# The second output projection's bias moved from the closing stage into the attention, on GpSimd

## The chip, the cores and the metric

The kernel runs on one core of a Trainium2 chip. The metric is the device time of one execution in microseconds (us), the median of three runs of the kernel before. The core's engines are TensorE (PE in the profile, its weight loads PEld), VectorE (DVE), ScalarE (ACT), GpSimd (POOL) and the queues of SyncE (SP), which issues DMAs. The engines run independently and meet only at semaphores.

## The reference

A block of two attention layers, each followed by the same mixture of experts, over 4 sequences of 1024 tokens with 128 features, all float32:

```python
x = x + attn_a(layernorm(x))     # 16 heads of 8, causal, projections with low-rank additions, no bias
x = x + ffn(layernorm(x))        # 8 experts of 128-512-128, the best two of each token
x = x + attn_b(layernorm(x))     # 16 heads of 8, causal, keys and values from a latent; biases bq, bkd, bku, bo
x = x + ffn(layernorm(x))
```

The last line of `attn_b` is `return out @ Wo + bo`: this `bo`, 128 numbers that are added to every token, is what the change is about. `attn_a` ends in a projection without a bias.

## The kernel before

Tokens lie on the 128 partitions, as 32 tiles of 128 tokens; `x[:, t, :]` is tile t. The program is a row of blocks with a barrier of all engines between them: `project` (layer norm, queries, keys, values), `attention`, `close_attention` (output projection, residual, next layer norm, router), `route`, `experts`, then the same once more for layer b, and `close`. Names that begin with `aa_` and `oa_` belong to attention and closing of layer a, `ab_` and `ob_` to those of layer b. Both layers run the same two functions; in layer a `bo` is None.

**attention** goes through 16 groups (4 heads of one sequence each). A group has 12 units of 128 keys by up to 512 queries, in the order `UNITS`; the work of each engine at each unit is written out by hand in `BODY` and turned into `ORDER`. PE makes scores into `ab_st`, ACT exponentiates them into `ab_prob` (L772), PE multiplies by the values into `ab_pv` (L881). Beside it PE makes the score products of the next group once more into the three banks of `ab_ring`, where DVE takes the row maxima (L942). PE can't write a bank of the ring until DVE has read it. GpSimd has three duties: it masks the diagonal of eight units with `affine_select` (L736: units 0 to 3 and 8 to 11), it copies the next group's values (`values`, L698, ahead of unit 6), and it cuts the joined maxima into three parts (`cut_max`, L706 to L712, at units 0 and 6). At units 4 to 7 there is no masking. Group 0 and group 15 are written out; the 14 between run as a loop of 7 turns, one odd and one even group per turn.

**close_attention** works in 8 chunks of four tiles. For chunk n, PE multiplies by `wo` into `ob_o` (L1003); DVE adds the bank to x (L1059), then takes mean and variance (`norm.begin`, L206 to L222); GpSimd takes the inverse root by three Newton steps, 12 small operations (`norm.root`, L232 to L238), and normalizes one tile of the four (`norm.help`, L248); DVE normalizes the other three (`norm.finish`, L248); PE transposes (L267), ACT copies, PE makes the router's logits (L1015), and DVE takes the best two (L1043 to L1051). PE and DVE work on several chunks in turn: PE on projection n, transposes n-2 and logits n-3. In layer b GpSimd also adds `bo`, tile by tile (L1029), four tiles ahead of each `norm.root`, and DVE's residual add of chunk n waits until `4 * n + 4` of these are done.

The last sequence's softmax sums come late: in this stage SP fetches them, DVE inverts them (L564), SP stores the inverse (L568), loads the attention rows (L573) and the spread inverse into the space of `xn` (L579), and at n == 3 GpSimd multiplies the last two chunks' rows by it (L585).

Of the kernel before, what the change touches and what calls it, by code (L numbers as in the profile page):

```python
# [5 lines left out]
ALU = mybir.AluOpType  # L6
# [7 lines left out]
P = 128  # L14
D = 128
# [12 lines left out]
GROUPS = B * (H // HG)  # L28
# [116 lines left out]
ORDER = plan()  # L145
# [4 lines left out]
def skipped(item, first, last):  # L150

    what, x, y = item
    return (first and what == "copy" and y == 1) or (
        last and (what == "maxima" or (what in ("parts", "turn") and y == 1)))
# [430 lines left out]
        engine.tensor_tensor(self.cT[:, cols], self.cT[:, cols], self.spread[:, cols], ALU.mult).then_inc(self.scaled, 1)  # L585


def attention(nc, tag, v_sb, results, k, loaded, later, later_in, spent):

# [3 lines left out]
    with ExitStack() as ctx:  # L595
        sb = lambda n, s, d: ctx.enter_context(nc.sbuf_tensor(f"{tag}_{n}", s, d))
        ps = lambda n, s: ctx.enter_context(nc.psum_tensor(f"{tag}_{n}", s, F32))
        sem = lambda n: ctx.enter_context(nc.semaphore(f"{tag}_{n}"))
# [17 lines left out]
        ways_set, m_loaded = sem("ways_set"), sem("m_loaded")  # L616
        st_ready, st_free, sel_done, pv_done = sem("st_ready"), sem("st_free"), sem("sel_done"), sem("pv_done")
        o_copied = results.o_copied
        block = ctx.enter_context(nc.Block())

        def groups(eng, body):


            body(0, 0, 0, True, False)
            with eng.Fori(0, GROUPS // 2 - 1) as i:
                body(2 * i + 1, i, 1, False, False)
                body(2 * i + 2, i + 1, 0, False, False)
            body(GROUPS - 1, GROUPS // 2 - 1, 1, False, True)
# [60 lines left out]
        @block.gpsimd  # L689
        def _(pool):  # L690

            for s in spent:
                nc.gpsimd.sem_clear(s)
            spent[:] = [v_set, ring_ready, ring_free, joined, chain, cut_done, ways_set, m_loaded, st_ready, st_free,
                        sel_done, pv_done]

            def values(g, par):
                nc.gpsimd.tensor_copy(v[par][:, :, :, 0:HD],  # L698
                                      v_sb[:, g, :, :].rearrange("p t (h d) -> p t h d", d=HD)).then_inc(v_set, 1)

            def cut_max(n, half):


                parts = cut[half]
                pool.wait_ge(joined, n + 1)
                nc.gpsimd.tensor_tensor(parts[:, :, 0, :], mx[half][:], zero[:], ALU.add).then_inc(chain, 1)  # L706
                pool.wait_ge(chain, 3 * n + 1)
                nc.gpsimd.tensor_tensor(rest[:], mx[half][:], parts[:, :, 0, :], ALU.subtract).then_inc(chain, 1)
                pool.wait_ge(chain, 3 * n + 2)
                nc.gpsimd.tensor_tensor(parts[:, :, 1, :], rest[:], zero[:], ALU.add).then_inc(chain, 1)  # L710
                pool.wait_ge(chain, 3 * n + 3)
                nc.gpsimd.tensor_tensor(parts[:, :, 2, :], rest[:], parts[:, :, 1, :], ALU.subtract).then_inc(cut_done, 1)  # L712

            fill = pool.alloc_register(f"{tag}_fill")
            pool.reg_mov(fill, 0)
            nc.gpsimd.memset(zero[:], 0.0)
            values(0, 0)
            pool.wait_ge(v_set, 1)
            cut_max(0, 0)

            def body(g, nth, par, first, last):
                base = use_base(g)
                for u, (c, j) in enumerate(UNITS):
                    if u == 6 and not last:

                        if not first:
                            pool.wait_ge(pv_done, NU * g)
                        values(g + 1, 1 - par)
                    for what, x, y in ORDER[u]:
                        if what == "parts" and not skipped((what, x, y), first, last):  # L730
                            cut_max(2 * (g + y) + x, x)
                    if j >= 4 * c:
                        pool.wait_ge(st_free, base + use_at("scores", (u, SLOTS - 1), last) + 1)
                        pool.reg_mul(fill, fill, 2)
                        diag = prob[u % PBUF][:, :, 0:P]
                        nc.gpsimd.affine_select(out=diag, in_=diag, compare_op=ALU.is_ge, fill=fill, base=0,  # L736
                                                pattern=[[0, HG], [1, P]], channel_multiplier=-1
                                                ).then_inc(sel_done, 1)

            groups(pool, body)  # L740

        @block.scalar
        def _(act):
# [231 lines left out]
            groups(dve, body)  # L975


def close_attention(nc, tag, results, x, xn, xnT, xn_dram, wo, bo, router, top, at, ident, one_and_half):

    N = TILES // 4  # L980
    with ExitStack() as ctx:
        sem = lambda n: ctx.enter_context(nc.semaphore(f"{tag}_{n}"))
# [2 lines left out]
        logit_bank = [ctx.enter_context(nc.psum_tensor(f"{tag}_logits{i}", [P, 4, E_N], F32)) for i in range(2)]  # L985
        logits = ctx.enter_context(nc.sbuf_tensor(f"{tag}_logits", [P, TILES, E_N], F32))
        norm = Norm(nc, ctx, tag, x, xn, xnT, ident, one_and_half)
        made, added, biased = sem("made"), sem("added"), sem("biased")
        logits_made, logits_got, tops, at_done, xn_out = (sem("logits_made"), sem("logits_got"), sem("tops"),
                                                          sem("at_done"), sem("xn_out"))  # L990
        block = ctx.enter_context(nc.Block())
# [32 lines left out]
        @block.gpsimd  # L1024
        def _(pool):
            for n in range(N + 1):
                if bo is not None and n < N:
                    for t in range(4 * n, 4 * n + 4):
                        nc.gpsimd.tensor_tensor(x[:, t, :], x[:, t, :], bo[:], ALU.add).then_inc(biased, 1)  # L1029
                if n >= 1:  # L1030
                    norm.root(pool, n - 1)
                    norm.help(pool, n - 1)
                if n == 3:
                    for last in (N - 2, N - 1):
                        results.scale(pool, nc.gpsimd, last)

        @block.vector
        def _(dve):
            def top_of(c, i):

                if i == 0:
                    dve.wait_ge(logits_made, c + 1)
                    nc.vector.tensor_copy(logits[:, 4 * c:4 * c + 4, :], logit_bank[c % 2][:]).then_inc(logits_got, 1)  # L1043
                elif i < 5:
                    t = 4 * c + i - 1
                    dve.wait_ge(logits_got, c + 1)
                    nc.vector.max(top[:, t, :], logits[:, t, :]).then_inc(tops, 1)
                elif i < 9:
                    t = 4 * c + i - 5
                    dve.wait_ge(tops, t + 1)  # L1050
                    nc.vector.max_index(at[:, t, :], top[:, t, :], logits[:, t, :]).then_inc(at_done, 1)  # L1051

            for n in range(N + LAGGING):
                if n < N:
                    dve.wait_ge(made, n + 1)
                    if bo is not None:
                        dve.wait_ge(biased, 4 * n + 4)
                    xs = x[:, 4 * n:4 * n + 4, :]
                    nc.vector.tensor_tensor(xs, o_bank[n % 2][:].rearrange("p (i d) -> p i d", d=D), xs,  # L1059
                                            ALU.add).then_inc(added, 1)  # L1060
                    dve.wait_ge(added, n + 1)

                    norm.begin(dve, n)
                if 0 <= n - LAGGING < N:
                    for i in range(9):
                        top_of(n - LAGGING, i)
                if 0 <= n - 1 < N:
                    norm.finish(dve, n - 1)
                if n == 1:
                    results.invert(dve, B - 1, B)  # L1070
# [358 lines left out]
def hybrid_block(nc, a, out):  # L1429

    with ExitStack() as ctx:
# [153 lines left out]
        with nc.sbuf_tensor("v_sb", [P, GROUPS, QB, HG * HD], F32) as v_sb:  # L1585
            project(nc, "pa", x, xn, xnT, ident, one_and_half, x_in, None, v_sb, consts, loaded[0],
                    wA["q"][:], wA["k"][:], wA["v"][:], None, None, None, None, spent)
            attention(nc, "aa", v_sb, results[0], consts, loaded[0], later, later_in, spent)
        close_attention(nc, "oa", results[0], x, xn, xnT, xn_dram, wA["o"][:], None, router[:], top, at, ident,
                        one_and_half)  # L1590
        route(nc, "ra", top, at, consts, gate, take, give, tile_expert)
        experts(nc, "ea", xn_dram, y_dram, take, give, tile_expert, w1, w2, ident, gathered, put, 0)
        with nc.sbuf_tensor("v_sb2", [P, GROUPS, QB, HG * HD], F32) as v_sb:
            project(nc, "pb", x, xn, xnT, ident, one_and_half, None, (gate, y_dram), v_sb, consts, loaded[1],
                    b_wq[:], b_wku[:, 0:D], b_wku[:, D:2 * D], b_bq[:, 0:1], b_bk[:, 0:1], b_bv, {"wkd": b_wkd, "bkd": b_bkd}, spent)
            attention(nc, "ab", v_sb, results[1], consts, loaded[1], [], later_in, spent)
        close_attention(nc, "ob", results[1], x, xn, xnT, xn_dram, b_wo[:], b_bo, router[:], top, at, ident, one_and_half)
        route(nc, "rb", top, at, consts, gate, take, give, tile_expert)
        experts(nc, "eb", xn_dram, y_dram, take, give, tile_expert, w1, w2, ident, gathered, put, 1)
        close(nc, x, gate, y_dram, out)  # L1600
# [35 lines left out]
```

## Time and profile before

| | us |
|---|---|
| median of 3 runs (1684.28 to 1686.11) | 1685.37 |
| the profiled execution: its own time | 1688.23 |
| its span, first to last instruction | 1686.5 |
| PE busy, share of the span | 1383.3 (82%) |
| DVE busy | 1093.1 (65%) |
| ACT busy | 866.6 (51%) |
| GpSimd busy | 712.1 (42%) |
| closing stage of layer a, from its first matmul to the first instruction of `route` | 49.62 |
| closing stage of layer b, the same | 57.76 |

The shares are averages over stages that have different limits, so the closing and the attention are read as stretches of their own. A row of the timeline gives start, length, engine, line, operation, output and inputs; a row with "x4" merges four instructions; the time in brackets is how long the engine sat idle before it, and what it waited for.

### The profile page before, as it was taken

The page shows a single profiled execution, that of the slowest core. Times are in us where ns is not written, and L with a number is a line of the kernel's source. Part 1 is how long each engine was busy: PE and PEld are TensorE (multiplying, and loading weights), DVE is VectorE, ACT ScalarE, POOL GpSimd, SP SyncE. Part 2 cuts the span into 40 slices and gives each one's busy share as a digit, 9 for nine tenths or more (in the row PEclk, how much of TensorE's full clock was granted, in tenths as well). Part 3 has the DMA queues.
Part 4 walks back from the last instruction along what each step waited for, and adds up shares of the span by engine and source line. Part 5 has one row for each costly group of instructions (what it writes and reads, how often), then busy time and mean ns, then how long its engine had stood idle before and what let it go on. Part 6 is the DMA issues. An engine that isn't in the chain of part 4 may idle for free. (4 is left out here: it accounts for less than half of the span.)

```text
span 1686.5 us, 40321 instructions
## 1 busy us (share of the span) xinstructions
PE 1383.3 (82%) x12204; PEld 760.6 (45%) x12205; DVE 1093.1 (65%) x2447; ACT 866.6 (51%) x1382; POOL 712.1 (42%) x1373
## 2 busy tenths in 40 slices
PE   4459999999997659889475899999999956598982
PEld 2213433334332538777332343433433335387771
DVE  6468898888883862222373888888888736622223
ACT  2307777777776013333243377777777730233333
POOL 6502322223222627777564122322322236377774
PEclk9859999999999659999776699999999985599996
DMA  4952222222214201111368122221212141011116
GB/s 133 312 198 78 78 62 68 69 65 64 72 58 105 65 17 48 50 52 50 85 229 289 33 72 68 62 75 57 73 62 68 48 126 49 10 51 51 50 50 163
DMA packets 146064, 143.87 MB, mean 85 GB/s; under 512 B 21136, under 2 KB 130896, under 8 KB 145744
## 3 DMA queue, kind: packets, MB, share of 16 engines
q1 hardware_dynamic: 135952, 123.89, 23.9%
q0 software_dynamic: 9216, 18.89, 4.0%
q8 instruction: 29, 0.48, 0.1%
q10 hardware_dynamic: 832, 0.33, 0.1%
q14 instruction: 35, 0.29, 0.1%
HBM read 71.47 MB, written 70.78 MB: 84 GB/s over the span
## 5 line engine op out<-in xcount | busy, mean ns | idle before, releaser
L942 DVE TENSOR_REDUCE aa_ways<-aa_ring 128x1 f32<-128x512 f32 (+2 forms) x576 | 363.0, 685 | 46.2 <-PE aa_ring L803 20.8
L942 DVE TENSOR_REDUCE ab_ways<-ab_ring 128x1 f32<-128x512 f32 (+2 forms) x576 | 363.0, 685 | 46.1 <-PE ab_ring L803 20.8
L772 ACT ACTIVATE aa_prob<-aa_st 128x1024 f32<-128x1024 f32 (+3 forms) x384 | 294.8, 808 | 85.8 <-PE aa_st L863 82.2
L772 ACT ACTIVATE ab_prob<-ab_st 128x1024 f32<-128x1024 f32 (+3 forms) x384 | 294.8, 808 | 84.6 <-PE ab_st L863 81.0
L736 POOL TENSOR_SCALAR_AFFINE_SELECT aa_prob<-aa_prob 128x512 f32<-128x512 f32 x128 | 81.2, 634 | 293.5 <-ACT aa_prob L772 293.5
L736 POOL TENSOR_SCALAR_AFFINE_SELECT ab_prob<-ab_prob 128x512 f32<-128x512 f32 x128 | 81.2, 634 | 293.3 <-ACT ab_prob L772 293.3
L881 PE MATMUL ab_pv<-ab_prob,v 128*32 128x512 f32 (+3 forms) x1536 | 157.1, 497 | 1.4 <-POOL ab_prob L736 0.9
L881 PE MATMUL aa_pv<-aa_prob,v 128*32 128x512 f32 (+3 forms) x1536 | 157.0, 497 | 1.4 <-POOL aa_prob L736 0.9
L859 PE MATMUL ab_st<-qL,kL 48*128 48x512 bf16 (+3 forms) x768 | 135.1, 330 | 6.0 <-ACT ab_mrow L756 4.1
L859 PE MATMUL aa_st<-qL,kL 48*128 48x512 bf16 (+3 forms) x768 | 135.0, 330 | 6.0 <-ACT aa_mrow L756 4.1
L863 PE MATMUL ab_st<-qS,kS 48*128 48x512 bf16 (+3 forms) x768 | 133.5, 326 | 0.0
L863 PE MATMUL aa_st<-qS,kS 48*128 48x512 bf16 (+3 forms) x768 | 133.4, 326 | 0.0
L1355 DVE TENSOR_SCALAR eb_w1e<-w 128x512 f32 x72 | 31.6, 439 | 112.2 <-PE eb_h L1315 106.9
L1355 DVE TENSOR_SCALAR ea_w1e<-w 128x512 f32 x72 | 30.9, 429 | 111.3 <-PE ea_h L1315 109.5
L1370 ACT ACTIVATE ea_hs<-ea_h 128x512 f32<-128x512 f32 x72 | 43.0, 597 | 96.4 <-PE ea_h L1315 96.4
L1370 ACT ACTIVATE eb_hs<-eb_h 128x512 f32<-128x512 f32 x72 | 43.0, 597 | 95.9 <-PE eb_h L1315 95.9
L1284 POOL DMA_INDIRECT ea_xg<-xn_rows,take x72 | 72.7, 1009 | 30.5 <-issue 21.6
L1284 POOL DMA_INDIRECT eb_xg<-xn_rows,take x72 | 72.2, 1002 | 30.5 <-issue 21.6
L1324 PE MATMUL ea_y<-w,ea_hs 128*128 x576 | 82.7, 287 | 0.0
L1315 PE MATMUL ea_h<-ea_xT,ea_w1e 128*128 128x128 f32 x576 | 82.6, 287 | 0.0
L1315 PE MATMUL eb_h<-eb_xT,eb_w1e 128*128 128x128 f32 x576 | 82.6, 287 | 0.0
L1324 PE MATMUL eb_y<-w,eb_hs 128*128 x576 | 82.2, 286 | 0.0
(323 smaller groups left out, 2485.9 us busy)
## 6 DMA issues: line engine op xcount, KB each, us to landing
qL<-qL_parts SPq DMA_DIRECT2D x128, 96.0 KB
kL<-kL_parts SPq DMA_DIRECT2D x128, 96.0 KB
attention_rows<-aa_oT SPq DMA_DIRECT2D x32, 256.0 KB, 2.0
attention_rows<-ab_oT SPq DMA_DIRECT2D x32, 256.0 KB, 2.0
qS<-qS_parts SPq DMA_DIRECT2D x128, 48.0 KB
kS<-kS_parts SPq DMA_DIRECT2D x128, 48.0 KB
w<-in_w SPq DMA_DIRECT2D x2, 2048.0 KB, 11.9
xnT<-attention_rows SPq DMA_DIRECT2D x8, 512.0 KB, 6.6
```

The source lines that it names most:

```text
L736: nc.gpsimd.affine_select(out=diag, in_=diag, compare_op=ALU.is_ge, fill=fill, base=0, pattern=[[0, HG], [1, P]], channel_multiplier=-1).t ...
L772: nc.scalar.activation(prob[u % PBUF][:, ROWG * x:ROWG * (x + 1), 0:n], st[bank][:, :, 0:n], ACT.Exp, scale=SCALE).then_inc(st_free, 1)
L859: nc.tensor.matmul(st[bank][:, r, 0:n], kL[par][rows, s, keys], qL[par][rows, c, s, queries], start=True, stop=False, skip_group_check=True)
L863: last = nc.tensor.matmul(st[bank][:, r, 0:n], kS[par][rows, s, keys], qS[par][rows, c, s, queries], start=False, stop=True, skip_group_ch ...
L881: made = nc.tensor.matmul(pv[VW * h:VW * (h + 1), off:off + n], v[par][:, j, h, :], prob[w % PBUF][:, h, 0:n], start=(j == 0), stop=True, ...
L942: nc.vector.tensor_reduce(dst, src, AX.X, ALU.max).then_inc(ring_free, 1)
L1284: pool.indirect_dma_start(xg[t % UNROLL][:], None, xn_dram, bass.IndirectOffsetOnAxis(take[:, t:t + 1], 0)).then_inc(gathered[t % UNROLL], 16)
L1315: last = nc.tensor.matmul(h_bank[r % 2][:, f * P:(f + 1) * P], w1e[r % 2][:, f * P:(f + 1) * P], xT[r % 2][:], start=True, stop=True)
L1324: last = nc.tensor.matmul(y_bank[r % 2][:, 0:D], hs[r % 2][:, f, :], w2[:, bass.ds(e, 1), f, :], start=(f == 0), stop=(f == FC - 1))
L1355: nc.vector.tensor_scalar(w1e[r % 2][:], w1[:, bass.ds(e, 1), :].rearrange("p e f -> p (e f)"), 1.0, None, ALU.mult).then_inc(w1_ready, 1)
L1370: nc.scalar.activation(hs[r % 2][:].rearrange("p f s -> p (f s)"), h_bank[r % 2][:], ACT.Gelu).then_inc(h_ready, 1)
```

## The change

The 32 additions of `bo` in the closing of layer b go, and so does DVE's wait for them. In the attention of layer b GpSimd adds `bo` to four tiles of x in one instruction at unit 7 of every even group: eight instructions of 128x512, with the bias read broadcast over the four tiles. At its end GpSimd waits until all eight have been counted. A loop variable is renamed, as x is now an argument. Layer a computes as before.

```diff
@@ attention, GpSimd
-                    for what, x, y in ORDER[u]:
-                        if what == "parts" and not skipped((what, x, y), first, last):
-                            cut_max(2 * (g + y) + x, x)
+                    for what, half, y in ORDER[u]:
+                        if what == "parts" and not skipped((what, half, y), first, last):
+                            cut_max(2 * (g + y) + half, half)
+                    if u == 7 and par == 0 and bo is not None:
+                        tiles = x[:].rearrange("p (n t) d -> p n t d", t=4)[:, nth, :, :]
+                        nc.gpsimd.tensor_tensor(tiles, tiles, bo[:].unsqueeze(1).broadcast_to([P, 4, D]),
+                                                ALU.add).then_inc(biased, 1)
...
             groups(pool, body)
+            if bo is not None:
+                pool.wait_ge(biased, GROUPS // 2)
@@ close_attention, GpSimd
             for n in range(N + 1):
-                if bo is not None and n < N:
-                    for t in range(4 * n, 4 * n + 4):
-                        nc.gpsimd.tensor_tensor(x[:, t, :], x[:, t, :], bo[:], ALU.add).then_inc(biased, 1)
                 if n >= 1:
                     norm.root(pool, n - 1)
@@ close_attention, DVE
                     dve.wait_ge(made, n + 1)
-                    if bo is not None:
-                        dve.wait_ge(biased, 4 * n + 4)
@@ hybrid_block, layer b
-            attention(nc, "ab", v_sb, results[1], consts, loaded[1], [], later_in, spent)
-        close_attention(nc, "ob", results[1], x, xn, xnT, xn_dram, b_wo[:], b_bo, router[:], top, at, ident, one_and_half)
+            attention(nc, "ab", v_sb, results[1], consts, loaded[1], [], later_in, spent, x, b_bo)
+        close_attention(nc, "ob", results[1], x, xn, xnT, xn_dram, b_wo[:], router[:], top, at, ident, one_and_half)
```

GpSimd's program in the attention of layer b, the even group inside the loop, from the end of the cut at unit 6 to the first masking of unit 8, before (lines of the kernel before):

```order
L710 TENSOR_TENSOR ab_cut<-ab_rest,ab_zero 128x2x8
L711 REGISTER_ALU
L712 TENSOR_TENSOR ab_cut<-ab_rest,ab_cut 128x2x8
L733 REGISTER_ALU
L734 REGISTER_ALU
L736 AFFINE_SELECT ab_prob<-ab_prob 128x4x128
```

and the same place in the changed kernel, whose lines are numbered three to seven higher here:

```order
L713 TENSOR_TENSOR ab_cut<-ab_rest,ab_zero 128x2x8
L714 REGISTER_ALU
L715 TENSOR_TENSOR ab_cut<-ab_rest,ab_cut 128x2x8
L737 ISA
L737 TENSOR_TENSOR x<-x,b_bo 128x512
L740 REGISTER_ALU
L741 REGISTER_ALU
L743 AFFINE_SELECT ab_prob<-ab_prob 128x4x128
```

One addition of four tiles, and an instruction that sets its address, now stand between the last part of the cut and the first masking; in group 0 the addition stands there too, without the address.

GpSimd's program in the closing of layer b, around the two multiplications of the attention rows (L585), before:

```order
L238 TENSOR_TENSOR ob_rstd<-ob_rstd,ob_w 128x4
L248 TENSOR_SCALAR xn<-x,ob_mv,ob_rstd 128x128
L585 TENSOR_TENSOR xnT<-xnT,xn 128x512 x2
L1029 TENSOR_TENSOR x<-x,b_bo 128x128 x4
L232 TENSOR_TENSOR ob_w<-ob_rstd 128x4
L234 TENSOR_TENSOR ob_w<-ob_w,ob_minus_half_v 128x4
```

and in the changed kernel:

```order
L238 TENSOR_TENSOR ob_rstd<-ob_rstd,ob_w 128x4
L248 TENSOR_SCALAR xn<-x,ob_mv,ob_rstd 128x128
L585 TENSOR_TENSOR xnT<-xnT,xn 128x512 x2
L232 TENSOR_TENSOR ob_w<-ob_rstd 128x4
L234 TENSOR_TENSOR ob_w<-ob_w,ob_minus_half_v 128x4
```

The four additions that stood between two chunks' work on GpSimd are gone, here and ahead of the other chunks; what is left is the order that layer a has. On PE, DVE, ACT and SP no instruction is added, removed or moved.

## Rows read from the trace of the kernel before

**Rows 1.** Windows: the closings of layers a and b, attention b; columns as headed
```profile
core 0: us, PE busy (x) PEld busy (x) DVE busy (x) ACT busy (x) POOL busy (x), PEclk, DMA share, GB/s
546.05:595.67 49.62, 31.90 (x160) 29.98 (x160) 36.79 (x233) 4.78 (x8) 27.92 (x106) 0.64 0.25 67
1375.09:1432.85 57.76, 35.04 (x160) 33.01 (x160) 37.22 (x233) 4.78 (x8) 41.74 (x138) 0.56 0.21 57
926.00:1367.20 441.20, 425.09 (x4512) 164.88 (x4512) 373.01 (x611) 319.72 (x448) 114.28 (x273) 0.96 0.22 67
```
**Rows 2.** Waits of DVE, closing b: total us, times, longest us
```profile
DVE x L1059 <- POOL x L1029: 11.7, 7, 2.9
DVE ob_logits L1043 <- PE ob_logits L1015: 6.0, 3, 2.7
DVE xn L248 <- POOL ob_rstd L238: 1.2, 2, 0.8
```
**Rows 3.** Waits of DVE, closing a
```profile
DVE oa_logits L1043 <- PE oa_logits L1015: 6.0, 4, 2.7
DVE xn L248 <- POOL oa_rstd L238: 2.8, 2, 2.0
DVE x L1059 <- PE oa_o L1003: 2.4, 1, 2.4
```
**Rows 4.** Timeline of DVE, closing b: the first residual add and two later ones
```profile
1377.18 0.69 DVE L1059 TENSOR_TENSOR x<-ob_o,x 128x512 f32<-128x512 f32 x1 [2.41 <-POOL x L1029]
...
1411.94 0.69 DVE L1059 TENSOR_TENSOR x<-ob_o,x 128x512 f32<-128x512 f32 x1 [1.26 <-POOL x L1029]
...
1417.84 0.69 DVE L1059 TENSOR_TENSOR x<-ob_o,x 128x512 f32<-128x512 f32 x1 [1.26 <-POOL x L1029]
```
**Rows 5.** Timeline of GpSimd, closing b: one chunk's additions, and its help
```profile
1410.15 1.69 POOL L1029 TENSOR_TENSOR x<-x,b_bo 128x128 f32<-128x128 f32 x4
...
1415.16 0.92 POOL L248 TENSOR_SCALAR xn<-x,ob_mv,ob_rstd 128x128 f32<-128x128 f32 x1
```
**Rows 6.** Timeline of PE, closing a: the transposes of two chunks, a turn apart
```profile
571.67 1.11 PE L267 MATMUL oa_xT<-ident,xn 128*128 128x128 f32 x4 [4.57 <-DVE xn L248]
...
576.29 1.11 PE L267 MATMUL oa_xT<-ident,xn 128*128 128x128 f32 x4
```
**Rows 7.** Timeline of GpSimd, attention b, group 6: end of the cut, next masking
```profile
1119.58 0.22 POOL L712 TENSOR_TENSOR ab_cut<-ab_rest,ab_cut 128x16 bf16<-128x16 f32 x1
1130.42 0.63 POOL L736 TENSOR_SCALAR_AFFINE_SELECT ab_prob<-ab_prob 128x512 f32<-128x512 f32 x1 [10.61 <-ACT ab_prob L772]
```
**Rows 8.** Lines L308 and L942: duration in ns min/median/max, starts, forms
```profile
L308 POOL TENSOR_TENSOR x<-x,pb_y x8: 1256/1260/1424, 830.0 to 885.0; 128x512 f32<-128x512 f32 x8
...
L942 DVE TENSOR_REDUCE ab_ways<-ab_ring x576: 680/682/695, 926.7 to 1342.7; 128x4 f32<-128x512 f32 x80, 128x1 f32<-128x512 f32 x80, 128x2 f32<-128x512 f32 x32
```
**Rows 9.** Timelines of GpSimd and DVE around L585, closing a, then b
```profile
562.66 0.79 POOL L248 TENSOR_SCALAR xn<-x,oa_mv,oa_rstd 128x128 f32<-128x128 f32 x1
564.88 2.48 POOL L585 TENSOR_TENSOR xnT<-xnT,xn 128x512 f32<-128x512 f32 x2 [1.43 <-DMA xn<-attention_sums]
...
566.28 1.11 DVE L219 TENSOR_SCALAR oa_bits<-oa_v 128x4 int32<-128x4 int32 x1
...
1395.90 2.49 POOL L585 TENSOR_TENSOR xnT<-xnT,xn 128x512 f32<-128x512 f32 x2
```
**Rows 10.** Line L579: issue and landing in closing b; landing in a; all eight landings
```profile
L579 SPq DMA_DIRECT2D xn<-attention_sums x1: 528/528/528, 1386.6 to 1386.6; - x1
DMA to landing us min/median/max: 5.8/5.8/5.8
...
DMA to landing us min/median/max: 6.2/6.2/6.2
...
DMA to landing us min/median/max: 5.8/7.5/11.8
```
**Rows 11.** Line L568, the store of the inverse: all eight landings
```profile
DMA to landing us min/median/max: 1.5/1.6/2.5
```

More of the change, by code:

```diff
@@ L585, in scale, with attention @@
         engine.tensor_tensor(self.cT[:, cols], self.cT[:, cols], self.spread[:, cols], ALU.mult).then_inc(self.scaled, 1)
-def attention(nc, tag, v_sb, results, k, loaded, later, later_in, spent):
+def attention(nc, tag, v_sb, results, k, loaded, later, later_in, spent, x, bo):
     SCALE = float(HD) ** -0.5
@@ L618, in attention @@
         o_copied = results.o_copied
+        biased = None if bo is None else sem("biased")
         block = ctx.enter_context(nc.Block())
@@ L695, in _ @@
                         sel_done, pv_done]
+            if bo is not None:
+                spent.append(biased)
             def values(g, par):
@@ L740, in _ @@
             groups(pool, body)
+            if bo is not None:
+                pool.wait_ge(biased, GROUPS // 2)
         @block.scalar
@@ L975, in _, with close_attention @@
             groups(dve, body)
-def close_attention(nc, tag, results, x, xn, xnT, xn_dram, wo, bo, router, top, at, ident, one_and_half):
+def close_attention(nc, tag, results, x, xn, xnT, xn_dram, wo, router, top, at, ident, one_and_half):
     N = TILES // 4
@@ L987, in close_attention @@
         norm = Norm(nc, ctx, tag, x, xn, xnT, ident, one_and_half)
-        made, added, biased = sem("made"), sem("added"), sem("biased")
+        made, added = sem("made"), sem("added")
         logits_made, logits_got, tops, at_done, xn_out = (sem("logits_made"), sem("logits_got"), sem("tops"),
@@ L1587, in hybrid_block @@
                     wA["q"][:], wA["k"][:], wA["v"][:], None, None, None, None, spent)
-            attention(nc, "aa", v_sb, results[0], consts, loaded[0], later, later_in, spent)
-        close_attention(nc, "oa", results[0], x, xn, xnT, xn_dram, wA["o"][:], None, router[:], top, at, ident,
+            attention(nc, "aa", v_sb, results[0], consts, loaded[0], later, later_in, spent, x, None)
+        close_attention(nc, "oa", results[0], x, xn, xnT, xn_dram, wA["o"][:], router[:], top, at, ident,
                         one_and_half)
```

## The prediction

> **What bounds the kernel now.** Read the windows first [rows 1]. The program is a row of stages with barriers, so a stage that gets shorter shortens the whole, as long as what follows depends only on when the stage ends. The two closings are twins: the same function, the same 160 matmuls and 233 instructions of DVE, and they differ only in the 32 additions of the bias (138 instructions of GpSimd against 106). Layer a, without a bias, takes 49.62 us, layer b 57.76. The attention of layer b is bound elsewhere: PE is busy 425 of 441 us, DVE 373, GpSimd only 114.
>
> Then the waits of DVE say who is late in a closing. In b it waits 11.7 us, seven times, in front of its residual add for GpSimd's addition of the bias [rows 2]; in a that wait does not exist [rows 3]. Of the 11.7 us the first 2.41 are not the bias's doing [rows 4]: layer a waits 2.4 us at the same place for PE's first projection [rows 3]. So about 9.3 us are the bias.
>
> The timeline shows why. GpSimd's turn for one chunk is four additions, twelve small steps of the root and one tile of help; late in the stage the residual adds come every 5.90 us (1411.94 to 1417.84, [rows 4]). The additions take 1.69 us of these [rows 5], and DVE sits idle 1.26 us of each turn for them. GpSimd bounds the turn in b. Without the additions its turn would be about 5.9 - 1.7 = 4.2 us. In layer a PE's transposes come every 4.62 us [rows 6], so there PE is the next one late: 1.3 us of each turn is to be had, not 1.7.
>
> **The change part by part.**
>
> *The closing of layer b loses the additions and the wait.* What remains is, instruction for instruction, the closing of layer a. Its cost by the twin: 57.76 - 49.62 = 8.14 us saved. By the waits, as a second count: 9.3 us of waits for the bias go; the wait for the root that layer a shows in their place is 2.8 us against 1.2, so 1.6 come back; the wait for the logits is 6.0 in both; DVE is busy 37.22 in b and 36.79 in a, 0.4 less. That is 9.3 - 1.6 + 0.4 = 8.1 us. Both counts agree, and the whole of it is on the path, since `route` begins with DVE's work on the last logits.
>
> *What is late next.* In layer a GpSimd ends its help for chunk 2 at 563.45 and then sits 1.43 us until the spread inverse has landed [rows 9]; in b it came to this place only at 1395.90 and found the data there. In the changed kernel it comes 17.40 us after the stage's first matmul, as in a, so at 1375.09 + 17.40 = 1392.5. If the transfer is issued and lands as it did in b, 1386.6 + 5.8 = 1392.4 [rows 10], the wait is nothing, and the saving is 8.14 + 1.43 = 9.6 us; if all goes as in a, it is 8.1. The difference is mostly how long the store of the inverse ahead of it took: of eight landings the median is 1.6 us, the longest 2.5 [rows 11]. I take a third of the 1.43, 0.5 us, since the store of the first normalized rows will start earlier beside this transfer than it did in b. Sum: -8.1 - 0.5 = -8.6 us.
>
> *The attention of layer b gains eight additions of 128x512.* The trace has no addition of this shape in the attention, but GpSimd's addition to x of the same shape takes 1.26 us [rows 8]. It stands between the cut of unit 6 and the masking of unit 8, with no wait of its own. There GpSimd sits idle 10.61 us in an even group [rows 7], waiting for ACT, not the other way round. 1.26 us and an address of a few tens of ns end some 9 us ahead of that masking, so nothing queued behind it (the masking, and PE's product that waits for the masking) moves. Eight times this is 10.1 us of GpSimd, all of it beside other work: 0 on the path. Its cost is between 0 and these 10.1 us; no gain is possible there, since nothing is taken from the attention. I take 0, by the 10.61 us of cover. If the cover were gone, each addition would put its 1.26 us in front of PE's product.
>
> *The wait at the attention's end* is met long before: the last addition belongs to group 14, and all of group 15 runs after it. GpSimd adds no DMA and passes none. 0 us.
>
> Against the profiled execution: its span of 1686.5 us becomes 1677.9, and its own time of 1688.23 becomes 1679.6. That execution lies 2.9 us above the median of the runs, so the forecast for the median is 1685.37 - 8.6 = 1676.8 us.
>
> **The rivals.**
>
> *The additions hold up DVE in the attention* (slower). DVE takes the row maxima that free the three banks of the ring for PE, and is busy 85% of the stage. For it: in layer a's closing a step of DVE on 128x4 numbers took 1.11 us beside GpSimd's 128x512 multiplication [rows 9]; an instruction of this shape can hold DVE for most of its length. If each of the eight held DVE for its whole 1.26 us and DVE's work were on the path, the attention would grow by 10.1 us and the result be 8.1 less: +2.0, 1687.4 us. It decides from 8.14 / 8 = 1.0 us lost per addition. Against it: the 576 reductions of layer b lie between 680 and 695 ns [rows 8], although GpSimd's copies, cuts and maskings run beside many of them; yet none of those reads two tiles of this size.
>
> The Trainium skill, page "SBUF — State Buffer", section "Who interferes with whom", states that GpSimd and VectorE contend only for one shared pair of ports, held for a whole instruction, which a VectorE instruction takes with two inputs in SBUF or in certain fast modes, and that on trn2 a `tensor_reduce` never takes it. By that rule this rival costs 0, and the narrow 680 to 695 ns agree with it, without showing it for an addition of this shape.
>
> *The transfer becomes the wait* (faster, by less). The eight landings of the spread inverse reach 11.8 us [rows 10]. With that, GpSimd would wait from 1392.5 to 1386.6 + 11.8 = 1398.4, 5.9 us, 4.5 more than in layer a; the saving would be 8.14 - 4.5 = 3.6 us, 1681.7. Against it: the two that stood in a closing took 5.8 and 6.2.
>
> *The time is not the bias's* (no change): the closing of b would be longer than a's for another reason and stay at 57.8 us, 1685.4. Against it stand the equal counts of PE and DVE and the wait that names L1029.
>
> **How the numbers follow.** The forecast has a chance of 0.86, the late transfer 0.06, the held DVE 0.05, no change 0.03. The forecast's own range goes from the saving of 9.6 us to that of 8.1, with 0.9 us either side for the spread of the runs (1684.28 to 1686.11): 1674.9 to 1678.1. The range stretches this to 1680.3 to take in a good part of the way to the late transfer. Faster or slower counts from 0.2%, 3.4 us, about what a measurement here can tell from no change. Faster: the forecast and about two thirds of the late transfer, 0.90. Within: the rest of it and no change, 0.05. Slower: 0.05.
>
> **What would show it.** In the changed profile the closing of layer b should take 48 to 50 us, its granted clock stand nearer a's 0.64 than 0.56, the wait for L1029 be gone, and the turns of DVE's residual adds late in the stage fall from 5.90 to about 4.6 us, with PE without idle time between them. GpSimd's wait ahead of L585 should be 0 to 1.4 us. In the attention there should be eight additions of about 1.3 us, each ending some 9 us ahead of the next masking, reductions still of 680 to 695 ns, and a stage of 441 us. The prediction is wrong if the reductions or PE's idle time grow beside the additions, if the closing stays over 52 us, or if another stage changes by more than a few tenths of a microsecond.

## The result, and the profile after

The changed kernel is faster: 1678.38 us, the median of 7 runs (1674.91 to 1679.17), against 1685.66 us for the kernel before beside it (7 runs, 1683.12 to 1691.27). The ratio is 0.9955, with a 95% interval of 0.9942 to 0.9968; the medians lie 7.3 us apart, and the interval reaches from 5.4 to 9.8 us. The forecast was 1676.8 us and 8.6 us less.

The profiled execution took 1679.17 us, its span 1677.4 us, 9.1 less than before. The windows of the same three stages as in [rows 1], the closing of layer a, that of layer b and the attention of layer b:

```profile
544.80:594.40 49.60, 33.70 (x160) 31.91 (x160) 36.59 (x234) 4.78 (x8) 28.08 (x106) 0.57 0.25 67
1374.11:1422.96 48.85, 34.72 (x160) 32.80 (x160) 35.90 (x233) 4.78 (x8) 28.00 (x106) 0.57 0.25 68
924.90:1365.64 440.74, 424.02 (x4512) 164.71 (x4512) 372.86 (x611) 319.72 (x448) 124.16 (x281) 0.96 0.22 66
```

(The first window reaches a little into `route`, hence its 234 instructions of DVE.) The closing of layer b went from 57.76 to 48.85 us, 8.91 less. The attention of layer b is where it was (441.20 before), though GpSimd has 281 instructions in it instead of 273 and 9.9 us more to do. The waits of DVE in the closing of layer b, against [rows 2]:

```profile
DVE ob_logits L1049 <- PE ob_logits L1024: 6.4, 5, 2.7
DVE xn L248 <- POOL ob_rstd L238: 2.5, 2, 1.7
DVE x L1063 <- PE ob_o L1012: 2.4, 1, 2.4
```

The 11.7 us for the addition of the bias are gone. What is left is what layer a showed [rows 3], down to the 2.4 us for PE's first projection, which the profile of before had put down to the bias. Late in the stage DVE's residual adds and PE's transposes now come 4.61 us apart (timelines of the two engines), and no bracket with an idle time stands behind the transposes, where GpSimd set a turn of 5.90 [rows 4]. The last line is the window of one such turn.

```profile
1403.35 0.69 DVE L1063 TENSOR_TENSOR x<-ob_o,x 128x512 f32<-128x512 f32 x1
1407.96 0.69 DVE L1063 TENSOR_TENSOR x<-ob_o,x 128x512 f32<-128x512 f32 x1
...
1403.40 1.11 PE L267 MATMUL ob_xT<-ident,xn 128*128 128x128 f32 x4
1408.01 1.11 PE L267 MATMUL ob_xT<-ident,xn 128*128 128x128 f32 x4
...
1403.40:1408.01 4.61, 4.52 (x20) 4.23 (x21) 4.38 (x30) 0.60 (x1) 3.48 (x16) 0.50 0.00 0
```

GpSimd, busy 3.48 us of it, no longer sets the turn. PE is busy 4.52 of the 4.61 us, at a granted clock of 0.50, which is 1.2 GHz. DVE is busy 4.38 and has no idle time in a bracket either, so it is not shown that PE alone sets the turn: the two are nearly level.

In the attention, the timeline of GpSimd in group 6, and in a second block DVE's line of row maxima with its minimum, median and maximum in ns, against [rows 7, 8]:

```profile
1118.22 1.27 POOL L737 TENSOR_TENSOR x<-x,b_bo 128x512 f32 x1
1128.88 0.63 POOL L743 TENSOR_SCALAR_AFFINE_SELECT ab_prob<-ab_prob 128x512 f32<-128x512 f32 x1 [9.38 <-ACT ab_prob L781]
```

```profile
L951 DVE TENSOR_REDUCE ab_ways<-ab_ring x576: 677/682/695, 926.2 to 1341.2; 128x4 f32<-128x512 f32 x80, 128x1 f32<-128x512 f32 x80, 128x2 f32<-128x512 f32 x32
```

The addition took 1.27 us, and the masking behind it still waited 9.38 us for ACT, where it had waited 10.61. The longest of the 576 reductions took 695 ns, as before.

By stages, from the first instruction of each to that of the next, four executions in us:

| stage | before | after | after, again | additions left out |
|---|---|---|---|---|
| start and projection a | 96.6 | 95.1 | 95.5 | 95.7 |
| attention a, and up to the closing | 449.4 | 449.8 | 451.4 | 449.2 |
| closing a | 49.7 | 49.5 | 50.0 | 49.7 |
| router and experts a | 229.1 | 228.4 | 228.2 | 228.2 |
| projection b | 101.1 | 102.7 | 100.7 | 100.9 |
| attention b, and up to the closing | 449.2 | 448.6 | 448.3 | 448.7 |
| closing b | 57.8 | 48.9 | 48.8 | 48.7 |
| router and experts b, end | 253.6 | 254.4 | 253.8 | 253.5 |

Only the closing of layer b tells the kernels apart. In this table the other stages move by up to 2.2 us from one execution to the next, in both directions, and over all kernels here the projection of layer b moves most (98.1 to 102.7 us, though no kernel changes it). So a gain of 9 us in a stage appears in the timed runs as 6 to 10, by their medians or by their ratios.

### The profile page after: what moved, and what is told of

Same layout as the page of the kernel before. It is cut to its first block and busy times, and to the rows that moved or that the text cites. A ratio compares the mean times of both kernels' runs of the same rounds, so it can differ in the third digit from the quotient of the medians.

```text
span 1677.4 us, 40297 instructions
## 1 busy us (share of the span) xinstructions
PE 1386.9 (83%) x12204; PEld 762.9 (45%) x12205; DVE 1090.5 (65%) x2447; ACT 866.7 (52%) x1382; POOL 708.9 (42%) x1349
```

## The experiments

The theory: the closing of layer b is freed of its wait, and the attention pays nothing because GpSimd idles there longer than the additions take. The rival: the additions cost something in the attention, or the closing's time was not the bias's. "The changed kernel" is the kernel after; times in brackets are the range of the runs. The kernels with ten additions, with the additions at unit 9 and with L585 moved were run without the changed kernel beside them, and are set against it by their ratios to the kernel before and by their stages.

### Each half of the change alone

The kernel after once more. 

> The changed kernel once more, as the base of the other runs on this chip. Theory (GpSimd's additions bounded the closing of layer b, and cost nothing in the attention): 7 to 9 us less than before, closing b 48.5 to 49.6 us, attention b 440 to 441.5 us. Rival (the additions hold DVE or PE in the attention): the same total with an attention of layer b that is longer than that of layer a.

It took 1677.69 us (1676.02 to 1678.52), ratio to the kernel before there 0.9956, 0.9942 to 0.9970, with a closing b of 48.8 us. A third time, on another chip and beside other experiments. 

> The changed kernel, as the base of this call. Theory (the additions cost nothing): the same time as without them within 1 us. Rival (they cost some 0.2 us each, as the timed runs of the first call hint: 1675.2 without them against 1677.7 with them, though the stages of their traces do not show it): 1.5 to 2.5 us more than without them.

That gave 1675.32 us (1673.56 to 1678.14), ratio 0.9938, 0.9922 to 0.9955, closing b 49.1 us. The three ratios, 0.9955, 0.9956 and 0.9938, are 7.4 to 10.4 us. The kernel before had medians of 1685.66, 1683.73 and 1684.02 us beside these, so by the medians it is 7.3, 6.0 and 8.7 us.

The change without the additions (the bias `bo` is left out of the result):

```diff
-            attention(nc, "ab", v_sb, results[1], consts, loaded[1], [], later_in, spent, x, b_bo)
+            attention(nc, "ab", v_sb, results[1], consts, loaded[1], [], later_in, spent, x, None)
```

> The changed kernel without the eight additions in the attention: the bias bo is left out altogether. Theory: the additions lie in GpSimd's idle time, so the time is that of the changed kernel within 0.7 us, the two attention groups of a loop turn still 51.9 us. Rival (each addition holds DVE or PE for 0.1 to 1.27 us): 1 to 10 us less than the changed kernel.

It took 1675.20 us (1672.95 to 1676.84), ratio 0.9942, 0.9929 to 0.9956: 2.5 us under the changed kernel beside it, with intervals that overlap. So it was run again. 

> The changed kernel without the eight additions (bo left out) once more. Theory: within 1 us of the changed kernel. Rival: 1.5 to 2.5 us less.

1675.94 us (1672.13 to 1676.86), ratio 0.9939 (0.9921 to 0.9957), now 0.6 us over the changed kernel beside it. The hint did not repeat: the eight additions cost nothing that can be measured, and leaving them out gives no more than leaving them in.

The other half alone: the additions in the attention, and the closing of before with its own 32 (the bias is added twice):

```diff
+                if bo is not None and n < N:
+                    for t in range(4 * n, 4 * n + 4):
+                        nc.gpsimd.tensor_tensor(x[:, t, :], x[:, t, :], bo[:], ALU.add).then_inc(biased, 1)
...
+                    if bo is not None:
+                        dve.wait_ge(biased, 4 * n + 4)
```

> The closing of the kernel before together with the additions in the attention: the bias is added twice. Theory: the time of the kernel before within 1 us, closing b 57.8 us with DVE waiting some 11.7 us for L1029's additions, attention b 441 us. Rival (the additions cost in the attention): 1 to 10 us more than before.

1685.00 us (1682.42 to 1689.99), ratio 1.0006, 0.9996 to 1.0015: no change. The closing's window:

```profile
1371.78:1429.60 57.82, 35.34 (x160) 33.34 (x160) 37.25 (x234) 4.78 (x8) 41.76 (x138) 0.56 0.21 57
```

The waits of DVE:

```profile
DVE x L1068 <- POOL x L1038: 9.3, 6, 2.9
```

The stage is back at 57.82 us, and the wait reads 9.3 us, the figure that the prediction got by taking 2.4 from 11.7. A row of 2.4 us for PE's first projection stands apart again. The whole gain is the closing's; the attention neither gives nor takes.

### A cheaper addition where it was

The kernel before, with the four additions of 128x128 of each chunk made as one of 128x512:

```diff
-                    for t in range(4 * n, 4 * n + 4):
-                        nc.gpsimd.tensor_tensor(x[:, t, :], x[:, t, :], bo[:], ALU.add).then_inc(biased, 1)
+                    tiles = x[:, 4 * n:4 * n + 4, :]
+                    nc.gpsimd.tensor_tensor(tiles, tiles, bo[:].unsqueeze(1).broadcast_to([P, 4, D]),
+                                            ALU.add).then_inc(biased, 1)
...
-                        dve.wait_ge(biased, 4 * n + 4)
+                        dve.wait_ge(biased, n + 1)
```

> The kernel before with the four additions of 128x128 of a chunk in its closing as one of 128x512, DVE waiting for one in place of four. Theory (GpSimd's turn bounds the closing of b): a turn shorter by 1.69 - 1.27 = 0.42 us, so 5.48 in place of 5.90, in some six turns 2.5 us: closing b about 55.2 us, the time 2 to 3 us less than before. Rival (the closing is set by something else, and the wait for the bias is only the last of several): no change, closing b 57.8 us.

The addition fell from 1.69 us [rows 5] to 1.26, and the closing from 57.8 to 55.54 us, by its window:

```profile
1371.46:1427.00 55.54, 35.46 (x160) 33.57 (x160) 39.81 (x233) 4.78 (x8) 37.91 (x114) 0.53 0.22 60
```

What is left of DVE's wait for the bias:

```profile
DVE x L1060 <- POOL x L1029: 4.2, 3, 2.5
```

The stage is 2.2 us shorter, about the size that the theory gave. But its late turns are not GpSimd's any more: the residual adds come 5.49 and 5.59 us apart (1400.75, 1406.24, 1411.83), none of them waits, and GpSimd's additions come only 5.33 us apart. DVE's normalization beside the larger addition (DVE's line, then GpSimd's):

```profile
1404.50 1.82 DVE L248 TENSOR_SCALAR xn<-x,ob_mv,ob_rstd 128x128 f32<-128x128 f32 x3
1410.10 1.81 DVE L248 TENSOR_SCALAR xn<-x,ob_mv,ob_rstd 128x128 f32<-128x128 f32 x3
...
1404.72 1.26 POOL L1029 TENSOR_TENSOR x<-x,b_bo 128x512 f32<-128x512 f32 x1
1410.05 1.26 POOL L1029 TENSOR_TENSOR x<-x,b_bo 128x512 f32<-128x512 f32 x1
```

It takes 1.8 us, where it took 0.98 beside the four small ones (1409.71 in the kernel before) and 0.84 beside none; DVE's busy time rose from 37.22 to 39.81 us. For part of the time that it no longer waits, DVE is now held up: an addition of this size slows DVE in the closing. By the trace a quarter of the gain, 2.2 of 8.9 us, was to be had without moving anything. The timed runs do not show it: 1683.53 us (1681.65 to 1685.75), ratio 0.9995, 0.9986 to 1.0004; 2.3 us are 0.14%, at the edge of that interval.

### How much the attention can take

Spare additions of two constant tiles behind each of the eight, into tiles that nobody reads: five more, so that six stand in each place.

```diff
+                        for more in range(5):
...
+                            nc.gpsimd.tensor_tensor(extra[more % 2][:], k["ident"][:].unsqueeze(1).broadcast_to([P, 4, D]),
+                                                    bo[:].unsqueeze(1).broadcast_to([P, 4, D]), ALU.add).then_inc(biased, 1)
```

> The changed kernel with six additions of 128x512 in each of the eight places, five of them from constants into spare tiles that nothing reads: some 7.8 us of GpSimd in the 10.6 us that it has idle there. Theory (idle time covers them): the time of the changed kernel within 1 us, turns of two groups still 51.9 us, the wait ahead of the next masking about 2.8 us. Rival (each addition costs 0.2 us): 8 us more than the changed kernel; rival (each holds DVE for its length): up to 50 us more.

1674.28 us (1673.48 to 1677.19), ratio 0.9937, 0.9920 to 0.9955: as the changed kernel beside it, with 48 additions instead of 8. The six end 3.23 us ahead of the masking's release, and the reductions keep their length (the timeline of GpSimd, then the line of the reductions):

```profile
1113.95 1.27 POOL L738 TENSOR_TENSOR x<-x,b_bo 128x512 f32 x1
1115.18 6.18 POOL L743 TENSOR_TENSOR ab_extra<-ident,b_bo 128x512 f32<-128x512 f32 x5
1124.59 0.64 POOL L749 TENSOR_SCALAR_AFFINE_SELECT ab_prob<-ab_prob 128x512 f32<-128x512 f32 x1 [3.23 <-ACT ab_prob L787]
```

```profile
L957 DVE TENSOR_REDUCE ab_ways<-ab_ring x572: 680/683/696, 923.9 to 1336.8; 128x1 f32<-128x512 f32 x96, 128x4 f32<-128x512 f32 x80, 128x2 f32<-128x512 f32 x15
```

The same edit with eleven more, twelve in each place, longer than the idle time. 

> Twelve additions in each of the eight places, eleven of them into spare tiles: 15.6 us of GpSimd in 10.6 us of idle time. Theory (the cover is 10.6 us long, what is beyond it delays the masking of unit 8 and with it PE's product): 5 us in each of the eight groups, less what PE's lag of two units behind the scores takes up (a little over 2 us): 20 to 40 us more than the changed kernel. Rival (masking has more slack than its wait shows): under 10 us more.

1722.74 us (1721.47 to 1724.07), ratio 1.0221, 1.0201 to 1.0240: 47 us over the changed kernel beside it, all of it in the attention (487.60 us). The cover is real and it ends. But the price was larger than expected. Twelve additions end 14.72 us after the first began; the masking could have started 10.66 us after it, so it is 4.06 us late, and eight times that is 32 us. The chain from there, in the timelines of GpSimd and PE (the masking, then PE's next product by the masked tile), and below it two windows, the stretch after PE's idle time and the idle time itself (the 0.50 and 0.80 are the granted clock):

```profile
1132.92 1.27 POOL L738 TENSOR_TENSOR x<-x,b_bo 128x512 f32 x1
1134.15 13.54 POOL L743 TENSOR_TENSOR ab_extra<-ident,b_bo 128x512 f32<-128x512 f32 x11
1147.64 1.22 POOL L749 TENSOR_SCALAR_AFFINE_SELECT ab_prob<-ab_prob 128x512 f32<-128x512 f32 x2
...
1148.33 0.66 PE L896 MATMUL ab_pv<-ab_prob,v 128*32 128x128 f32 x8 [3.61 <-POOL ab_prob L749]
```

```profile
1148.33:1153.30 4.97, 4.97 (x44) 2.49 (x44) 1.29 (x2) 2.41 (x3) 1.16 (x2) 0.50 0.00 0
1144.72:1148.33 3.61, 0.00 (x1) 0.01 (x1) 1.02 (x2) 0.81 (x1) 3.61 (x5) 0.80 0.04 14
```

PE idles 3.61 us of the 4.06 (the first 0.44 us of lateness it doesn't notice, where a little over 2 us was expected: in the changed kernel the masked tile is ready 0.44 us before PE needs it, 1128.88 + 0.63 against 1129.95). Then it runs 4.97 us with a granted clock of 0.50, which is 1.2 GHz, and so loses about half of these, 2.5 us. Together 6.1 us; the turn of two groups grew from 51.9 to 57.91 us, by 6.0. Eight times 6.0 is 48.

Ten in each place, to see the same beside a short idle time. 

> Ten additions in each of the eight places, nine of them of two constant tiles into spare tiles. Ten take 10 x 1.227 = 12.3 us (twelve took 14.72 from the first's start to the next masking), where the masking is 10.66 us after the start of the first: it is 1.6 us late, 0.44 us of which TensorE does not notice. Theory of the overrun alone: TensorE idles 1.2 us in each place, 8 x 1.2 = 9.4 us more than the changed kernel, ratio 1.001, attention 450 us. Rival (an idle of TensorE in the attention also halves its granted clock for a while, as after the idle of 3.61 us with twelve, where the turn of two groups grew by 6.0 us): 8 x (1.2 + 2.4) = 29 us more, ratio 1.012, attention 469 us.

1692.50 us (1687.55 to 1695.80), ratio 1.0045, 1.0031 to 1.0059. The attention took 462.10 us, 21.4 more than in the changed kernel, which lies between the two figures. PE's wait for the masking, the windows around one place (idle, then the stretch after it), and last the window of the same products in the changed kernel:

```profile
PE ab_pv L896 <- POOL ab_prob L749: 9.4, 8, 1.2
```

```profile
1134.96:1136.14 1.18, 0.00 (x1) 0.01 (x1) 1.01 (x2) 0.81 (x1) 1.18 (x3) 1.00 0.13 41
1136.14:1139.26 3.12, 3.12 (x29) 1.52 (x31) 0.61 (x2) 0.81 (x1) 1.17 (x2) 0.50 0.00 0
```

```profile
1129.95:1133.07 3.12, 3.12 (x54) 1.68 (x52) 2.54 (x5) 2.84 (x4) 1.27 (x2) 1.00 0.09 20
```

The overrun was worked out right: eight waits of 1.2 us, 9.4 in all. But after only 1.18 us of idle PE again ran at 0.50, here for 3.12 us, in which it made 29 matmuls instead of 54. Half of 3.12 is 1.56; with the idle time 2.7 us, and the turn of two groups took 54.66 us, 2.8 over 51.9. So the theory of the overrun alone falls, and the rival had the mechanism but too high a price for a short idle time.

### Idle time of GpSimd, or when PE needs its result

The eight additions moved by two units, to between two maskings where GpSimd idles only 0.50 us:

```diff
-                    if u == 7 and par == 0 and bo is not None:
+                    if u == 9 and par == 0 and bo is not None:
```

> The eight additions are moved by two units, from ahead of the ten idle microseconds to between two maskings with 0.50 us of idle between them. Theory (what decides is not the idle of GpSimd but when TensorE needs the masked tile): the second masking is late by 1.27 - 0.50 = 0.77 us; in the trace of the changed kernel it ends at 1130.64 us and TensorE multiplies by its tile at 1132.80, 2.2 us later, and the next masking has 1.16 us of idle ahead, so nothing waits: the same time as the changed kernel, ratio to the kernel before 0.995, attention 440 to 442 us. Rival (an addition costs what its idle time does not cover): 8 x 0.77 = 6.2 us more than the changed kernel, ratio 0.999, attention 447 us.

1675.34 us (1673.00 to 1675.95), ratio 0.9943, 0.9928 to 0.9957, attention 440.30 us: as the changed kernel. GpSimd's timeline there:

```profile
1126.80 0.63 POOL L743 TENSOR_SCALAR_AFFINE_SELECT ab_prob<-ab_prob 128x512 f32<-128x512 f32 x1 [10.62 <-ACT ab_prob L781]
1127.40 1.26 POOL L737 TENSOR_TENSOR x<-x,b_bo 128x512 f32 x1
1128.62 0.64 POOL L743 TENSOR_SCALAR_AFFINE_SELECT ab_prob<-ab_prob 128x512 f32<-128x512 f32 x1
1129.73 0.63 POOL L743 TENSOR_SCALAR_AFFINE_SELECT ab_prob<-ab_prob 128x512 f32<-128x512 f32 x1 [0.47 <-ACT ab_prob L781]
```

The second masking is late now (no idle time ahead of it), the third no longer. In the changed kernel PE needs the second tile 2.2 us after it is ready; here 1.5 us of these are left (1129.26 to 1130.72), so nobody waits. The 10.6 us of idle time were the safe place; that an addition outlasts GpSimd's idle time does not by itself cost anything.

### The multiplications at L585

In the changed kernel GpSimd comes to the two multiplications of the attention rows at 1391.54, waits 0.40 us, and the next chunk's root starts late, for which DVE waits 1.69. One edit moves both behind the next chunk's help:

```diff
-                if n == 3:
+                if n == 4:
```

> The changed kernel, with the two multiplications of GpSimd (L585) issued after the root and the helping of group 3 instead of group 2. Theory (in the closing the critical order is GpSimd's: the two hold up the root of group 3): the root of group 3 starts at about 1391.6 on the changed kernel's clock instead of 1394.44, VectorE's wait of 1.69 us for it goes and TensorE's 2.08 with it, about 0.4 us come back as a wait for the root of group 4; the transfer has landed, so the 0.40 goes too. The closing is 1.0 to 1.5 us shorter, 47.3 to 47.9 us; the time about 0.08% under the changed kernel's. Rival (the wait only moves, to the root of group 4, which the two then hold up): closing 48.5 to 49 us, a wait of 1.3 to 1.7 us one group later.

The closing took 48.70 us, 0.15 less than in the profiled execution of the changed kernel and within the 48.7 to 49.1 us of the other executions with this closing, so the 1.0 to 1.5 us expected did not come; timed 1675.48 us (1673.74 to 1677.06), ratio 0.9949, 0.9936 to 0.9962. The wait for the root did go, and another thing took its place. GpSimd's multiplications, DVE's normalization beside them, and the same line of DVE a chunk later:

```profile
1392.23 2.48 POOL L585 TENSOR_TENSOR xnT<-xnT,xn 128x512 f32<-128x512 f32 x2
...
1392.51 2.54 DVE L248 TENSOR_SCALAR xn<-x,ob_mv,ob_rstd 128x128 f32<-128x128 f32 x3
...
1398.83 0.84 DVE L248 TENSOR_SCALAR xn<-x,ob_mv,ob_rstd 128x128 f32<-128x128 f32 x3
```

DVE's three instructions took 2.54 us instead of 0.84. They began 0.28 us after the multiplications did and ended 0.34 us after them: GpSimd's instructions held DVE's up, 1.7 us, as much as the wait had been. No semaphore is in this, so these two engines do not meet only at semaphores. Both theory and rival fall here: the wait did not move to the next root, it became a hold. The Trainium skill, page "SBUF — State Buffer", section "Who interferes with whom", says that a `tensor_scalar` in a fast mode needs the ports that GpSimd uses, and that whichever engine is first keeps them for its whole instruction. The trace agrees, with 2.54 against 0.84 us; which mode the instructions ran in it does not show.

The other edit leaves one multiplication where it was and moves one:

```diff
-                if n == 3:
-                    for last in (N - 2, N - 1):
-                        results.scale(pool, nc.gpsimd, last)
+                if n in (3, 4):
+                    results.scale(pool, nc.gpsimd, N - 5 + n)
```

> The changed kernel, with one of the two multiplications of GpSimd (L585) after the helping of group 2 as it was and the other after that of group 3. Theory: root 3 is held up by one multiplication (1.27) and the 0.40 of waiting for the transfer, VectorE waits about 0.4 instead of 1.69; root 4 is held up by the other, about 0.3: the closing is 0.6 to 1.2 us shorter, 47.7 to 48.3 us. Rival (both holds in full): 48.5 to 49 us or longer.

Closing 48.50 us, 0.35 less than in the profiled execution of the changed kernel and 0.2 under the shortest of the others, short of the 0.6 to 1.2 expected; timed 1674.47 us (1671.72 to 1677.37), ratio 0.9945, 0.9932 to 0.9958. One place of two, DVE's normalization and GpSimd's multiplication:

```profile
1387.28 1.86 DVE L248 TENSOR_SCALAR xn<-x,ob_mv,ob_rstd 128x128 f32<-128x128 f32 x3
...
1387.80 1.26 POOL L585 TENSOR_TENSOR xnT<-xnT,xn 128x512 f32<-128x512 f32 x1
```

Each multiplication held DVE for about 1.0 us (1.86 and, in the next chunk, 1.79 us instead of 0.84). By the timed runs neither variant can be told from the changed kernel, so none here is shown to beat it.

## Why the prediction was right or wrong

**The closing, 8.14 us by the twin.** Right in kind and size: 8.91 us were measured, and the half that holds the old closing is back at 57.82 us. By the second count, from [rows 1, 2] and the lines above: 9.3 us of waits for the bias go, 1.3 come back as waits for the root (1.2 to 2.5; 1.6 were expected), 0.4 as waits for logits (none expected), and DVE is busy 1.3 less (37.22 to 35.90; 0.4 expected). 9.3 - 1.3 - 0.4 + 1.3 = 8.9. That the prediction's two counts agreed on 8.1 was luck in part, since three of the second one's four terms came out otherwise and offset each other. The late turn is 4.61 us, as forecast, with GpSimd's own at 4.1 (1401.97 to 1406.08 between two of its helps; 4.2 forecast). That PE is the next one late holds only narrowly: DVE is as good as full too.

**The term for the transfer, 0.5 us, was sized a little too small.** The prediction bounded GpSimd's wait ahead of L585 by 0 and 1.43 us and took a third of the saving. The rows of the changed kernel:

```profile
1390.75 0.79 POOL L248 TENSOR_SCALAR xn<-x,ob_mv,ob_rstd 128x128 f32<-128x128 f32 x1
1391.95 2.53 POOL L585 TENSOR_TENSOR xnT<-xnT,xn 128x512 f32<-128x512 f32 x2 [0.40 <-DMA xn<-attention_sums]
```

The wait was 0.40 us, so 1.03 of 1.43 fell away, and closing b is 0.77 us shorter than the twin of [rows 1]. In the other eight profiled executions of kernels with the changed closing (but the two that move L585) it was 0.62 and 0.19 us once each and under 0.15, without a bracket, six times, with closings of 48.7 to 49.1 us. That is 0.5 to 0.9 us under the twin's 49.62, and nowhere the upper bound of 1.43, not even without a wait. The three longest of these closings (48.9 to 49.1) had no wait, but a hold of DVE in its place, as the next paragraph shows. In layer a the same wait lay between under 0.15 and 1.66 us over all kernels here but the two that move L585, and the closing a between 48.7 us (the shortest wait) and 50.1 (1.56 and 1.66). So the one profile's 1.43 and 49.62 were samples, not constants of the twin, and that 8.14 + 0.5 came so near to 8.91 is in part luck.

**What the second count missed** is a hold of the kind seen with L585 moved. In the kernel before, DVE's normalization beside L585 [rows 9] took 1.78 us, in the changed one the chunk at that place 0.84, and L585 held only a small operation, 0.33 instead of 0.17:

```profile
1395.46 1.78 DVE L248 TENSOR_SCALAR xn<-x,ob_mv,ob_rstd 128x128 f32<-128x128 f32 x3
```

```profile
1391.28 0.84 DVE L248 TENSOR_SCALAR xn<-x,ob_mv,ob_rstd 128x128 f32<-128x128 f32 x3
1394.17 0.33 DVE L214 TENSOR_SCALAR ob_v<-ob_mv 128x4 f32<-128x4 f32 x1
```

That is 0.9 of the 1.3 us by which DVE's busy time fell. It is worth some 0.3 us at most: in three other executions with the changed closing the same normalization took 2.81 or 2.82 us, and the stage 48.9 to 49.1. The hold falls where DVE would wait for GpSimd's next root anyway (1.69 us in the changed kernel): the next chunk's normalization began 23.8 us after the stage's first matmul in these three, and 23.4 to 23.8 in the six others. Here the prediction had the row (1.11 us for a step of 128x4) and used it only for the attention.

**The attention, 0 us.** Right. The addition takes 1.27 us (1.26 taken), ends 9.38 us ahead of the masking, and with or without it the time is the same. Six are free too. The sentence on what it would cost without cover, 1.26 us each in front of PE's product, was wrong both ways. With 0.50 us of idle it costs nothing, as PE's slack takes it; and once PE does wait, its loss is more than the lateness, because the clock falls: 2.8 us for 1.2 of waiting.

**The rivals.** The additions do not hold DVE in the attention, though one of the same size holds its TENSOR_SCALAR in the closing (1.8 us instead of 0.84, above). Two rows of DVE's reductions, three instructions each, run beside the addition at 1118.22:

```profile
1117.02 1.87 DVE L951 TENSOR_REDUCE ab_ways<-ab_ring 128x1 f32<-128x512 f32 x3
1119.12 1.89 DVE L951 TENSOR_REDUCE ab_ways<-ab_ring 128x1 f32<-128x512 f32 x3 [0.22 <-PE ab_ring L812]
```

They take the length they always take, while a TENSOR_SCALAR beside GpSimd's addition or multiplication does not. So the prediction's rule from the same section of the Trainium skill, that a `tensor_reduce` never takes the shared ports, held here, as the maximum of 695 ns shows. The late transfer did not occur in any execution. That the time was not the bias's is excluded by the two halves.

**What was to show it.** Closing b in 48 to 50 us, no wait for L1029, the turn of 4.6, eight additions well ahead of the masking and a wait of 0 to 1.4 at L585 were all seen. Two signs were wrong. The granted clock was to stand nearer 0.64 than 0.56 and was 0.57; but so was that of closing a in the same execution, at 49.60 us, where [rows 1] show 0.64 with 49.62. The mean clock of this stage says nothing of its length: PE idles in it and is late only in a part. And "another stage changes by more than a few tenths" was too strict a test: projection b differed by 1.6 us, the start with projection a by 1.5 and the experts of b by 1.1 with no change to them, as in executions of all other kernels here.

**The forecast of 1676.8** added the closing's saving to the median. The three ratios put the changed kernel 7.4 to 10.4 us under the kernel before on the same chip, the medians 6.0 to 8.7; the forecast's 8.6 lies among them. The first result, 1678.38, is 1.6 us above it, and its runs reach from 1674.91 to 1679.17: an offset of this size is within the spread of the other stages.

## What to carry to other kernels

Work moved off the engine that bounds a short stage into another engine's idle time is worth the stage's new bound, not the work's length: look for a twin of the stage without the work, and ask which engine is late next. What the receiving stage can take is set by when a consumer needs the result behind it, which a few doses of spare work measure; beyond that point count PE's idle time and the half-rate matmuls after it. Before a GpSimd instruction on large tiles is moved, look what DVE will run beside it.

## What the runs showed of the hardware

- An idle time of PE of 1.18 us in an otherwise full stage was followed by 3.12 us at a granted clock of 0.50, one of 3.61 us by 4.97 us at 0.50. The loss behind the wait (the growth of the turn less the wait) was 1.6 and 2.4 us a time, more than the 1.18 us of waiting in the first case.
- Three of DVE's TENSOR_SCALAR of 128x128 took 2.54 to 2.82 us beside two 128x512 multiplications of GpSimd instead of 0.84, and 1.8 to 1.9 beside one, or beside one addition of this size; DVE's reductions out of `ab_ring` beside additions of the same size kept 677 to 696 ns.
- In a late turn of the changed closing PE was busy 4.52 of 4.61 us at a granted clock of 0.50, after idle times of 4.31, 1.42 and 2.08 us earlier in the stage.
- One addition of GpSimd over 128x512 took 1.26 us where four over 128x128 took 1.69; in a row of twelve each took 1.23 us from start to start.
